# Attention stage: the tails of two groups of heads multiplied by their values together, with new work lists for three engines

**Profile.** The page is one execution under the profiler, slowest core; times in us unless marked ns, Lnnn a source line. Parts: engine busy times, 40 slices in busy tenths (PEclk is TensorE's granted clock), DMA queues, the critical chain, the costliest instruction groups (busy, mean ns, idle before and its releaser), DMA issues.

```text
span 798.4 us, 11827 instructions
## 1 busy us (share of the span) xinstructions
PE 671.8 (84%) x4160; PEld 436.7 (55%) x4160; DVE 614.9 (77%) x1219; ACT 502.2 (63%) x682; POOL 309.8 (39%) x250
## 2 busy tenths in 40 slices
PE   6882059999999878999999999899998999008998
PEld 5761037988888633455455545464443445005887
DVE  5998876878877387887777685987998899896433
ACT  2235614444553346796896897766655999796883
POOL 4354612576777645234412420003430444693000
PEclk9996559999999998999999999999999999558999
DMA  9937533466634570010013000001100613101343
GB/s 296 327 110 262 197 97 126 122 173 173 148 66 54 103 255 1 1 49 28 1 49 132 1 27 28 28 28 74 58 26 7 231 53 132 53 0 53 115 151 106
DMA packets 59541, 78.68 MB, mean 99 GB/s; under 512 B 7904, under 2 KB 47712, under 8 KB 59488
## 3 DMA queue, kind: packets, MB, share of 16 engines
q1 hardware_dynamic: 49936, 61.10, 22.8%
q0 software_dynamic: 7872, 14.82, 8.3%
q10 hardware_dynamic: 1680, 2.08, 0.8%
HBM read 50.59 MB, written 27.39 MB: 98 GB/s over the span
## 4 chain that ended last, share of the span: by engine, by line
PE 53%; DVE 15%; ACT 14%; issue 5%; POOL 2%; DMA 1%; POOLq 0%; ACTq 0%; DVEq 0%
PE bank L2430 11%; PE bank L2197 8%; PE bank L2141 8%; PE bank L2461 5%; ACT x L1341 3%; PE bank L1486 3%; PE bank L1580 3%; PE bank L1543 3%; PE bank L1540 2%; PE bank L1520 2%; DVE above L803 2%; ACT wgateT L2090 2%; DVE qx L1215 1%; DVE high L1921 1%; POOL wupT L1807 1%
## 5 line engine op out<-in xcount | busy, mean ns | idle before, releaser
L1341 ACT ACTIVATE x<-bank,bic 128x512 f32<-128x512 f32 x160 | 105.9, 699 | 35.2 <-PE bank L1520 34.3
L1215 DVE TENSOR_REDUCE qx<-bank 128x4 f16<-128x616 f32 x128 | 98.7, 802 | 24.9 <-PE bank L1486 23.7
L2141 PE MATMUL bank<-ux,uwh 128*128 128x512 f16 x384 | 92.1, 382 | 0.4 <-ACT ux L2035 0.4
L2141 PEld LDWEIGHTS bank<-ux,uwh 128*128 128x128 f16 x384 | 37.7, 98 | 46.8 <-issue 2.5
L2391 ACT ACTIVATE wgateT<-bank 128x512 f32<-128x512 f32 x32 | 19.1, 598 | 66.1 <-PE bank L2430 62.2
L1486 PE MATMUL bank<-Kb,qTb 128*128 128x308 bf16 x256 | 54.2, 300 | 7.6 <-DVE qx L1215 2.9
L1142 POOL CAST qx<-q 128x1024 f16<-128x1024 f32 x8 | 8.8, 1097 | 112.3 <-PE bank L1501 103.2
L1520 PE MATMUL bank<-qT,K 128*128 128x512 f16 x128 | 47.9, 384 | 4.7 <-ACT x L1341 3.8
L2430 PE MATMUL bank<-xh,wh 128*128 128x512 f32 x128 | 50.2, 392 | 0.4 <-issue 0.4
L2141 PE MATMUL bank<-ux,uwl 128*128 128x512 f16 x192 | 50.2, 384 | 0.0
L2430 PE MATMUL bank<-xl,wh 128*128 128x512 f32 x128 | 49.9, 390 | 0.0
(11 more groups left out here) (440 smaller groups left out, 1948.7 us busy)
## 6 DMA issues: line engine op xcount, KB each, us to landing
x_dram<-x SPq DMA_DIRECT2D x4, 1024.0 KB, 5.4
xr<-in_w1T SPq DMA_DIRECT2D x8, 512.0 KB
xr<-in_w3T SPq DMA_DIRECT2D x8, 512.0 KB
xr<-in_w2T SPq DMA_DIRECT2D x8, 512.0 KB
row_dram<-xn SPq DMA_DIRECT2D x8, 512.0 KB, 3.0
x_dram<-xr SPq DMA_DIRECT2D x8, 512.0 KB, 2.9
x<-x_dram SPq DMA_DIRECT2D x8, 512.0 KB, 4.7
xT<-in_xT SPq DMA_DIRECT2D x7, 512.0 KB, 7.3
```

The source lines that it names most:

```text
L1215: dve.tensor_reduce(qx[:, k, g * GH:(g + 1) * GH, MROW].rearrange("p (u h) -> p u h", u=2), pair[i][:].rearrange("p (u x) -> p u x", u=2)[ ...
L1341: act.activation(pr[g % 2][h], S_[u % 2], ACT.Exp, bias=bic[:, s // 2, h // GH:h // GH + 1], scale=1.0 / 16).then_inc(p_done, 1)
L2141: mm = pe.matmul(bank[j][:, m * TB:(m + 1) * TB], w[:, c * HI + cols:c * HI + cols + P], x[:, part, c * TB:(c + 1) * TB], start=(w is uwh ...
```

**Old kernel.**

- median of 3 runs: 797.47 us (797.04 to 798.3)
- profiled execution, its own time: 800.19 us
- span of the profile: 798.4 us
- TensorE matmul busy, whole span: 671.8 us (84%)
- VectorE busy: 614.9 us (77%)
- ScalarE busy: 502.2 us (63%)
- mean granted TensorE clock: 0.933
- first and last exponential of the attention stage begin: 289.4 us, 521.2 us
- first long run of matmuls of the next stage begins: 544.42 us

**Computes.**

```python
x = x + _L0_xattn_ref(_layernorm(x), ctx_1024, ...)
x = x + _L0_ffn_ref(_layernorm(x), ...)              # 8 experts
x = x + _L1_xattn_ref(_layernorm(x), ctx_1024, ctx_1024, mask, W_out)   # the stage changed
x = x + _L1_ffn_ref(_layernorm(x), ...)

def _L1_xattn_ref(query, key, values, mask, W_out):  # N 4, Q 1024, K 154
    energy = einsum('nqhd,nkhd->nhqk', q, k)
    energy = where(mask == 0, -1e20, energy)
    attn = softmax(energy / sqrt(256), axis=-1)
    return einsum('nhqk,nkhd->nqhd', attn, v).reshape(N, Q, 256) @ W_out.T
```

**Patch.** The tails of two neighbouring groups are now handled as a pair of units. The key and value layouts are dealt anew: a tail tile holds two heads of the first group in partitions 0 to 63 and two of the second in 64 to 127. The two tail products become four matmuls of 64 partitions by 64 columns each, two for each half of bank 3. The order in a pair of groups is: four heads of the first, both tails, four heads of the second. The number of scores (20 in a step) and of exponentials is the same, and so is the work of every other kind. The tables of letters are replaced by one word for each engine and step that holds every piece of work, the scores and exponentials too; the dummy matmuls `d` in the first step are placed anew, and three refinements of a norm are now letters of their own (`i`), and so are the two parts of the last norm (`E`, `F`).

```diff
     vx[..., 0:HD] = heads[:, 0:P]
-    vr = np.zeros((B, 4, 32, HEADS // 4, 4, 2 * HD), np.float32)
+    vr = np.zeros((B, 2, 2, 32, HEADS // 8, 2, 2, 2 * HD), np.float32)
+    last = heads[:, P:S2].reshape(B, SR, HEADS // 8, 2, 2, 2, HD)
+    for a in range(2):
+        for h in range(2):
+            vr[:, a, h, 0:SR, :, :, h, 0:HD] = last[:, :, :, a, :, h]
+            vr[:, a, h, 0:SR, :, :, h, HD:2 * HD] = 1.0
...
-            FIRST_PE = ("M", "MMM", "MQMMM", "MM", "M", "QM", "BQ", "", "mm", "mm", "", "", "", "mm", "mm", "mm", "m", "m", "mqm", "mqmqbq")
-            LATER_PE = ("mm", "m", "m", "m", "mm", "mm", "m", "am", "", "wWm", "qm", "q", "", "qm", "", "m", "m", "", "b", "q")
-            FIRST_ACT = ("", "", "Q", "", "", "B", "Q", "ooCQ", "", "", "", "", "", "", "o", "", "", "ob", "q", "qqcq")
-            LATER_ACT = ("", "", "o", "", "", "", "", "o", "fk", "", "k", "q", "oq", "", "q", "", "b", "o", "", "cq")
-            FIRST_DVE, SECOND_DVE, LATER_DVE = "sRYMMMMssRnMMMMMMMMMxsmmmmnsmmmmmmmmmnmmnm", "ssmmmmmmmnmmmsmRAmnmrmmmnnv", "mmmmmmmnmmmnmAmmxrmnmmnv"
-            END_PE = ("", "", "x", "", "x", "a", "x", "wW", "x", "x", "x", "x", "x")
-            END_ACT = ("", "", "o", "x", "xS", "", "", "f", "xW", "x", "x", "Rx", "x", "x")
-            LAST_DVE, END_DVE = "HNPnNPNPnANPvnNPn", "NPnHNPLENP"
...
+            PE_STEPS = ("mddmmdmsmsqsddmdmdsmsmdsmsqdssmVTsmbVsqmtsmmssmmsmtmsms",
+                        "mmsmsmqVqmsTmsmVsbmstsmmssmsmtqsmsVmqssamTmmVmssmtmsqsmtsqmVmmTqssbwWsqts",
+                        "smVmssmtmssmmVsmsamsTsmqstmsVmsmstqsmVmssqmTmbswsWsqts",
+                        "sVsssstssVsT",
+                        "sasVswsstWsstsxssVsTVttxawWDxxxxxx")
+            ACT_STEPS = ("eeeqeeeeeqeeb",
+                         "oeceqeeeoekeekeqeqbeoeoeceeeeeqeeqfeeooeeeqeqebqceoeeq",
+                         "eeoeeeekeefeoeqeeoeeqebeqkeoeceeq",
+                         "eeeoeeeeeWeefoeeeoeeeeeeexooSxf",
+                         "Rxxxxxx")
+            DVE_STEPS = ("smmmmsRimmmmimimmmmmsmxmsmnmmmmmmmmmmmnsmsmmsmRmmmmnmnmi",
+                         "imimmmmmnmnmmmrAn",
+                         "mmmmnmmmvmmmnmmnmmmmxrAn",
+                         "vHnNNNPNNnAnvPPPnnHNN",
+                         "AEPFPNPP")
+            def steps(words):
+                return (words[0], words[1]) + (words[2],) * (NQ - 3) + (words[3], words[4])
...
                 def exponent(s, n):
-                    u, g = s * UNITS + n, s * G + n // (GH + 1)
-                    h = n % (GH + 1)
+                    u, first, at = s * UNITS + n, s * G + n // PAIR * 2, n % PAIR
+                    tail = at in TAILS
+                    dst = pr[at - GH][GH] if tail else pr[0][at] if at < GH else pr[1][at - TAILS[1] - 1]
                     act.wait_ge(s_full, u + 1)
-                    if g >= 2:
-                        act.wait_ge(v_done, g - 1)
+                    if first:
+                        act.wait_ge(v_done, first if at > TAILS[1] else first - 1)
...
+                    if c == "W":
                         act.wait_ge(f_cp, 2 * DC)
+                        act.wait_ge(s_full, (NQ - 2) * UNITS)
                         act.copy(uwh[:], wgateT[:].rearrange("p c n -> p (c n)")).then_inc(u_wh, 1)
...
                 def score(s, n):
...
+                    if at in TAILS:
+                        o = at - GH
+                        for c in range(2):
+                            mm = pe.matmul(dst, Kr[b % 2][:, 2 * c + first // 2, o, :], qT[s % 2][:, 2 * (first + c) + o, :, :].rearrange("p k t -> p (k t)"),
+                                           start=(c == 0), stop=(c == 1))
...
-                def values(n, heads):
+                def values(n):
...
-                        if n >= 2:
+                        if n:
                             pe.wait_ge(n_done, n - 1)
-                    pe.wait_ge(p_done, n * (GH + 1) + heads[-1] + 1)
-                    for j in heads:
-                        if j < GH:
-                            pe.matmul(O_[n % 2][j * 32:(j + 1) * 32, :], V[b % 2][:, g * GH + j, :], pr[n % 2][j], start=True, stop=False,
-                                      skip_group_check=True)
-                        else:
-                            pe.matmul(O_[n % 2], Vr[b % 2][:, g, :], pr[n % 2][j], start=False, stop=True,
-                                      skip_group_check=True).then_inc(v_done, 1)
+                    pe.wait_ge(p_done, n // 2 * PAIR + (PAIR if second else GH))
+                    for j in range(GH):
+                        mm = pe.matmul(O_[second][j * 32:(j + 1) * 32, :], V[b % 2][:, g * GH + j, :], pr[second][j],
+                                       start=not second, stop=bool(second), skip_group_check=True)
+                    if second:
+                        mm.then_inc(v_done, 1)
+
+                def tail_values(n):
+                    if n >= NQ * G:
+                        return
+                    b, i = n // G // 2, n % G // 2
+                    if n:
+                        pe.wait_ge(n_done, n)
+                    pe.wait_ge(p_done, n // 2 * PAIR + GH + 2)
+                    for c in range(2):
+                        rows = slice(c * SW, (c + 1) * SW)
+                        for o in range(2):
+                            mm = pe.matmul(O_[c][o * SW:(o + 1) * SW, :], Vr[b % 2][rows, i, o, :], pr[o][GH][rows, :],
+                                           start=bool(c), stop=not c, skip_group_check=True)
+                    mm.then_inc(v_done, 1)
...
+                    if c == "V":
+                        values(i)
+                    if c == "T":
+                        tail_values(2 * i)
+                    if c == "d":
+                        kept_running(1, bank[3])
```

More of the change, by code:

```diff
@@ L33 @@
 HEADS, HD = 16, 16
+SW = 4 * HD
 HI = 768
@@ L83, in attention_layouts @@
     kx = np.zeros((B, 2, 64, HEADS // 2, S2), np.float32)
-    kT = heads.reshape(B, S2, HEADS // 2, 2, HD).transpose(0, 3, 4, 2, 1)
+    kT = heads.reshape(B, S2, HEADS // 8, 2, 2, 2, HD).transpose(0, 5, 6, 3, 2, 4, 1).reshape(B, 2, HD, HEADS // 2, S2)
     for r in range(3):
@@ L207, in norm_rstd, with rsqrt_begun, rsqrt_refined, norm_rsqrt @@
     ch.link(dve.tensor_tensor(rstd, rstd, tmp, ALU.mult))
-def norm_rsqrt(dve, ch, rstd, var, tmp, between=None):
+def rsqrt_begun(dve, ch, rstd, var, tmp):
     ch.link(dve.tensor_scalar(tmp.bitcast(I32), var.bitcast(I32), 1, None, ALU.arith_shift_right))
     ch.link(dve.tensor_scalar(rstd.bitcast(I32), tmp.bitcast(I32), -1.0, float(0x5f3759df), ALU.mult, ALU.add))
-    for _ in range(3):
[L215 to L219, removed]
+def rsqrt_refined(dve, ch, rstd, var, tmp):
+    ch.link(dve.tensor_tensor(tmp, rstd, rstd, ALU.mult))
+    ch.link(dve.scalar_tensor_tensor(tmp, tmp, -0.5, var, ALU.mult, ALU.mult))
+    ch.link(dve.scalar_tensor_tensor(rstd, tmp, 1.5, rstd, ALU.add, ALU.mult))
+def norm_rsqrt(dve, ch, rstd, var, tmp):
+    rsqrt_begun(dve, ch, rstd, var, tmp)
+    for _ in range(3):
+        rsqrt_refined(dve, ch, rstd, var, tmp)
 def build(nc, a, out):
@@ L278, in key_loads, with key_tail, raw_tail @@
             eng.dma_start(raw[1][:], a["kb"][b]).then_inc(k_in, 16)
[L280 to L284, removed]
+        def key_tail(t, rows, h, a):
+            return t[rows].rearrange("p (a i) o s -> p a (i o) s", a=2)[:, a, :, (2 * a + h) * 32:(2 * a + h) * 32 + SR]
+        def raw_tail(kraw, rows, a):
+            return kraw[rows, 4 * a:4 * a + 4, P:S2]
         def masked_keys(dve, raw, Kb, b):
@@ L295, in key_heads @@
             act.activation(K[rows, :, h, :], raw[0][rows, :, 0:P], ACT.Copy, scale=any16[rows, b:b + 1]).then_inc(k_hi, 1)
-            for o in range(2):
-                act.activation(key_tail(Kr, rows, h, o), raw_tail(raw[0], rows, o), ACT.Copy, scale=any16[rows, b:b + 1]).then_inc(k_hi, 1)
+            for a in range(2):
+                act.activation(key_tail(Kr, rows, h, a), raw_tail(raw[0], rows, a), ACT.Copy, scale=any16[rows, b:b + 1]).then_inc(k_hi, 1)
         def key_remainders(dve, raw, K, Kr, b, h):
@@ L303, in key_remainders @@
                                      ALU.mult, ALU.subtract).then_inc(k_lo, 1)
-            for o in range(2):
-                dve.scalar_tensor_tensor(key_tail(Kr, rows, h, o), raw_tail(raw[0], rows, o), any16[rows, b:b + 1],
-                                         key_tail(Kr, rows, h, o), ALU.mult, ALU.subtract).then_inc(k_lo, 1)
+            for a in range(2):
+                dve.scalar_tensor_tensor(key_tail(Kr, rows, h, a), raw_tail(raw[0], rows, a), any16[rows, b:b + 1],
+                                         key_tail(Kr, rows, h, a), ALU.mult, ALU.subtract).then_inc(k_lo, 1)
         x1 = sb(resid, "x1", [P, NT, D])
@@ L1038, in build @@
             V = [V0, sb(st, "V1", [P, HEADS, 2 * HD])]
-            Vr = [sb(st, f"Vr{i}", [P, G, P]) for i in range(2)]
```

(229 more changed lines are left out.)

39 lines of the change are left out of this document (11 added, 28 removed).

**Forecast.** The prediction took TensorE's own work to bound the attention steps, with ScalarE near behind; 8.4 us from six full steps and 1.2 us at the ends summed to 9.6 us, giving 787.9 us, 8 times in 10 between 783.0 and 794.5.

**Effect.** Change in run time: -3.0%.

The changed kernel takes 774.57 us (median of 4 runs, 771.92 to 775.02), the kernel before 797.88 us (median of 4). The ratio is 0.9699 with a 95% interval of 0.9673 to 0.9726: 3.0% faster, 23.3 us. The profiled execution took 774.31 us, its span is 772.5 us. The profiles are 25.9 us apart, mostly because the one of the kernel before is of an execution of 800.19 us.

The account below looks back on a forecast made before the run.

Parts of the forecast that it names:

- the sign of the forecast: Whole kernel: faster, through TensorE work saved by the quarters; chances 0.88 for faster, 0.05 for the same, 0.07 for slower.
- TensorE's own work sets the length of a step: Middle of the attention stage: TensorE, busy 27.48 of 28.30 us, bounds a step, so work taken from it should show.
- the quarters run side by side: Tails in the attention stage: two groups' tails cost one pass of 0.86 us, saving 1.72 us of TensorE a step.
- The way to the other side: Tails: quarters don't overlap, nothing saved, 0.25 us wait in each of sixteen pairs, 801.5 us; slower had chance 0.07.
- The term for the middle: Six full steps of the attention stage: 1.4 us saved in each, 8.4 us together.
- the two ends bring 1.2 us: Both ends of the attention stage, where TensorE is less full: 1.2 us for the saving and the new lists together.

**Why the prediction was wrong.**

The prediction was 787.9 us, 9.6 us faster; the kernel became 23.3 us faster, to 774.57 us. The direction was right and the size far off, outside the range of 783.0 to 794.5 us.

The main cause of the gain is the new order of work on the three engines, in which TensorE is busy for all 24.88 us of a step in the middle of the stage. With the new order alone, and each group's tails as one product on the full array as before, the kernel took 784.97 us, 13.6 us less than the 798.56 us of the kernel before on the same chip. The quarters (two groups' tails as four products on the four quarters of the array) take a further 10.4 us off that. Without the new order they bring nothing: with the quarters in the old order the kernel took 799.94 us, 1.0021 times the time before (1.0008 to 1.0034). The two parts don't add up: the second needs the first. The prediction had the gain come from the quarters' saving, and gave the order only the part of letting it through; the sign of the forecast came out right mostly for another reason than the one it named.

**That TensorE's own work sets the length of a step, read from its being busy for 27.48 of 28.30 us.** This step failed. A matmul's row in the trace shows how long it lasts, and that is longer than the time that it costs among others: a score of 512 columns lasts 0.38 us, and in a filled chain costs 0.22 us. Where TensorE waits often and shortly, busy time covers part of the waits. With the old tails in the new order a step was 26.23 us with TensorE filled throughout, so before, at 28.23 us, 2.00 us were waits and not the 0.8 us that the busy time leaves open. The chain of waits gave a sign of this: in a middle step before, 17.3% of it was ScalarE's exponentials and 17.1% "issue", the short gaps that stand behind hand-overs, so TensorE alone didn't carry it. The Trainium skill, in "Perfetto Trace Analysis" under "Identifying the Most-Contended Engine", says that the share of matmul busy time is not a good measure of how close a kernel is to the roofline. This trace agrees: 27.41 us of 28.23 busy, and 7% still to be had. The reason given there, that pipelined instructions look smaller in the trace, isn't what this trace shows: here they look larger, 0.38 us against 0.22.

**That the quarters run side by side, so that two groups' tails cost one pass of 0.86 us and a step saves 1.72 us.** The mechanism is right, the size a little off. Four products on different quarters take 1.02 us instead of 0.86, so a step saves 1.40 us by the pieces of the chain, 1.35 us by whole steps of the new order with and without the quarters. The way to the other side that the prediction named, quarters that don't overlap, didn't happen.

**That each of the six full steps gets 1.4 us shorter.** The term for the middle was mis-sized: a middle step fell by 3.35 us, from 28.23 to 24.88, 13.4 us over the four that repeat exactly. Of that, 2.00 us are the waits that the new order removes, and 1.35 us the quarters. The prediction gave the new order nothing in the middle steps beyond letting the saving through; it was worth more than the saving.

**That the two ends bring 1.2 us.** This term was mis-sized too. Outside the four steps that repeat exactly, the stage became 12.0 us shorter in the profiles, 6.9 us ahead of them and 5.2 us behind; for the same stretches, two full steps among them, the prediction had 4.0 us. The new order with full-array tails already gives 5.0 and 2.7 us there. Ahead of the four steps VectorE is the busier engine after the change: it now works for 63.7 of 69.0 us where it worked for 63.6 of 75.8, so the time is filled better, with the same work. Not all of it need be the order: the profile before is of an execution 2.3 us above the median, and ahead of the four steps its granted clock was 0.86 for 24.8 us, where the one after had 0.92 for 22.05 us. With the lower of the two clock levels at half the full one, that difference is worth 1.7 us at most, by estimate.

**Why almost nothing of the saving came through in the old order.** In its middle steps, with the quarters, ScalarE worked for 5.07 of 9.30 us in the middle third and for all 9.26 us of the last; in the kernel before it was 5.04 of 9.40 us and 9.38 of 9.38. That looked like the cause, but it isn't all of it: with the quarters in the old order and about 1.9 us of ScalarE's work a step left out, the kernel took 798.47 us and the step fell by 0.47 us, and TensorE then waited for VectorE's maxima instead. So the old step reads as a chain through three engines with several waits close behind each other. With the quarters in the old order the step had 3.1 us of waits (27.95 us against the 24.88 of the same work in the new order), where the kernel before had 2.0: most of what TensorE saved turned into waiting. A part of that may be the pairing itself, since the quarters need both groups' tails and both halves of the output tile; the old order with paired tails on the full array wasn't run. Which single place in the old order does most isn't settled. Two orders with the maxima spread over the old steps took 834.97 and 827.71 us, 4.5% and 3.8% slower than the kernel before, with the same work; the granted clock fell to between 0.91 and 0.99 in their middle steps, and what else costs the time isn't shown. Keeping the halves of the projection apart is a small part: with them joined in the new order the kernel took 774.17 us, no more than the changed kernel, and its middle steps were 0.4 us longer on average.

**What to carry to other kernels.**

Before you count what less work on the busiest engine brings, read from the chain of waits whether that engine ever waits; the busy time of pipelined instructions can hide short waits, here 1.2 of 2.0 us a step. Where it does wait, an order that fills it is worth the waits by itself and can let a saving through nearly in full (here 10.4 us), while the same saving in the old order may turn into waiting. And treat the order as a quantity with a large spread: with the work unchanged, four orders of this stage, all with the quarters, took 774.6, 799.9, 827.7 and 835.0 us.

**What the runs showed of the hardware.**

- Four f32 products of 64 partitions by 64 columns by 512, on different quarters of the array, two for each half of the kernel's `bank[3]` (1,024 f32 columns wide), take 1.02 us together, next to 0.99 us for four of 128 partitions by 32 columns and 0.86 us for one on the full array.
- The piece behind such a split product is longer: a score takes 0.32 us there instead of 0.22, a maximum 0.37 instead of 0.26. That is 0.10 us for each return to the full array, behind the four heads' strips and the quarters alike; behind a product on the full array the maximum takes 0.26 us as elsewhere. The Trainium skill says in "TensorEngine Tiling (Array Packing)", under "Key Properties", that a change of the tiling mode drains the engine. The trace fits: the next weight load, 0.10 us long, starts 0.08 us before the end of the quarters' piece (at 410.71 of 410.79 us, first line), and 0.44 us before the end of a full-array product's piece (at 396.19 of 396.63 us in the kernel before, second line). That the drain is what holds it back is inferred.

```profile
410.71 0.10 PEld L1550 LDWEIGHTS bank<-qT,K 128*128 128x128 f16 x1 [0.81 <-issue]
396.19 0.10 PEld L1486 LDWEIGHTS bank<-Kb,qTb 128*128 128x128 bf16 x1 [0.39 <-DVE qx L1215]
```

- The granted clock can differ between two executions of the same program. In one stretch that two kernels share, 22.05 us passed at a mean granted clock of 0.92 and 20.73 us at 1.00, with as many matmuls (147). In the first TensorE had been busy for 2.71 of 4 us before the clock fell; in the second it was busy for only 1.37 of 4 us at one place, and the clock stayed.
